# A first stage reordered by image groups, and a wavelet synthesis whose two coarse sums are kept 128 columns wide

**Profiler page.** How to read it: one execution, slowest core, us unless ns; L and a number is a source line. 1 busy time by engine, 2 the same in 40 slices (tenths; PEclk the granted TensorE clock), 3 DMA queues, 4 the chain that set the end, 5 groups by cost and what they waited for, 6 DMA issues and landing times.

```text
span 548.5 us, 13246 instructions
## 1 busy us (share of the span) xinstructions
PE 496.5 (91%) x4494; PEld 415.7 (76%) x4494; DVE 392.4 (72%) x700; ACT 325.5 (59%) x516; POOL 331.6 (60%) x462
## 2 busy tenths in 40 slices
PE   1992888999999999999999998998888999999996
PEld 1691666877787778777877776786567989999996
DVE  6596445675887688768877785786669777777765
ACT  1200223267776677677766777676577676787771
POOL 8130223257877686778777766865366675766761
PEclk9996889999999999999999999999789999999999
DMA  8600015348666857685767876667123444454421
GB/s 245 204 2 0 1 29 88 59 69 131 115 119 106 136 104 120 103 133 105 125 106 143 130 125 100 115 106 203 63 79 135 156 154 144 152 179 168 154 88 39
DMA packets 75375, 62.17 MB, mean 113 GB/s; under 512 B 7312, under 2 KB 70848, under 8 KB 75328
## 3 DMA queue, kind: packets, MB, share of 16 engines
q1 hardware_dynamic: 74480, 61.37, 51.8%
q10 hardware_dynamic: 848, 0.19, 0.2%
HBM read 23.52 MB, written 4.19 MB: 51 GB/s over the span
## 4 chain that ended last, share of the span: by engine, by line
PE 76%; DVE 7%; ACT 5%; issue 5%; DVEq 2%; POOL 2%; SPq 1%; DMA 0%; POOLq 0%; ACTq 0%
PE PO L1425 8%; PE PM L1506 5%; PE PM L1310 4%; PE S L1402 4%; PE S L1375 4%; PE S L1310 4%; PE S L1311 4%; PE S L1312 4%; PE PM L1312 4%; PE PM L1311 4%; PE S L1356 3%; PE PO L1310 3%; PE PO L1311 3%; PE PO L1312 3%; PE S L1371 3%
## 5 line engine op out<-in xcount | busy, mean ns | idle before, releaser
L499 POOL TENSOR_SCALAR_AFFINE_SELECT PT<-PT 128x512 f32<-128x512 f32 x128 | 78.4, 636 | 64.1 <-ACT PT L803 64.1
L803 ACT ACTIVATE PT<-S 128x1536 f32<-128x1536 f32 x64 | 92.7, 1448 | 8.7 <-PE S L1406 7.9
L1122 DVE TENSOR_REDUCE mx<-S 128x4 f32<-128x1024 f32 x64 | 76.7, 1199 | 27.8 <-PE S L1375 27.8
L1425 PE MATMUL PO<-PT,Va 128*32 128x256 f32 (+1 forms) x1024 | 56.2, 338 | 5.3 <-POOL PT L499 5.3
L457 POOL TENSOR_TENSOR QR<-QF,QB 128x512 f32<-128x512 f32 x32 | 37.0, 1157 | 37.7 <-ACT QB L760 37.3
L1098 DVE RECIPROCAL SC<-SC 128x256 f32<-128x256 f32 x32 | 55.6, 1737 | 0.2
L1425 PEld LDWEIGHTS PO<-PT,Va 128*32 128x32 f32 x1024 | 27.4, 110 | 27.7 <-issue 8.5
L1125 DVE TENSOR_REDUCE mx<-S 128x4 f32<-128x512 f32 x64 | 43.4, 679 | 5.7 <-PE S L1391 5.7
L781 ACT COPY OS<-PO 128x512 f32<-128x512 f32 x32 | 18.7, 586 | 40.6 <-PE PO L1425 40.6
L1402 PE MATMUL S<-QK 98*128 98x256 bf16 x256 | 39.6, 278 | 3.5 <-DMA QK<-mB 2.5
L1310 PE MATMUL PM<-xTH,w1H 128*128 128x256 f32 x128 | 38.9, 304 | 3.9 <-DVE xTL L1106 3.6
(11 more groups left out here) (204 smaller groups left out, 1517.3 us busy)
## 6 DMA issues: line engine op xcount, KB each, us to landing
QK<-QB SPq DMA_DIRECT2D x192, 128.0 KB, 3.9
farena<-in_wx SPq DMA_DIRECT2D x16, 515.0 KB, 3.9
farena<-in_wx SPq DMA_DIRECT2D x16, 512.0 KB, 3.7
hN<-in_x SPq DMA_DIRECT2D x8, 512.0 KB, 9.2
AU<-OS SPq DMA_DIRECT2D x32, 128.0 KB, 3.9
SC<-OS SPq DMA_DIRECT2D x32, 128.0 KB, 3.6
out_h<-fin SPq DMA_DIRECT2D x15, 256.0 KB, 2.1
QK<-mB SPq DMA_DIRECT2D x64, 4.0 KB
```

The costliest lines, as they stand in the source:

```text
L499: pool.affine_select(out=v, in_=v, compare_op=ALU.is_ge, fill=0.0, base=0, pattern=[[0, GH], [1, P]], channel_multiplier=-1).then_inc(s_se ...
L803: nc.scalar.activation(PT[:, g, :], S2[:, :], ACT.Exp, scale=float(D) ** -0.5).then_inc(s_exp, 1)
L1122: dve.tensor_reduce(m[:, 1, :], S1[:, 0:1024].rearrange("p (h q) -> p h q", h=GH), AX, ALU.max).then_inc(s_mx, 1)
L1425: ins = mm(dst, vb[:, kt, h, :, :].rearrange("p d c -> p (d c)"), pr, start=(kt == 0), stop=(kt == 1), skip_group_check=True)
```

**Old kernel.**

| | us |
|---|---|
| median of 3 runs | 552.38 |
| profiled execution, its own time | 550.26 |
| profiled execution, span of the trace | 548.5 |
| TensorE busy in the span | 496.5 (91%) |
| VectorE busy in the span | 392.4 (72%) |
| ScalarE busy in the span | 325.5 (59%) |
| GpSimd busy in the span | 331.6 (60%) |

**Task.**

```python
for _ in range(LEVEL):                        # LEVEL = 3
    cur, h, v, d = _dwt2(cur)
    details.append((h, v, d))
aw = sigmoid(cur.reshape(B, -1) @ Wa + ba)
rec = cur * aw[:, :, None]
for (h, v, d), (Wd, bd) in zip(reversed(details), det_params):
    flat = jnp.stack([h, v, d], axis=1).reshape(B, -1)
    w = softmax(flat @ Wd + bd, axis=-1)
    rec = _idwt2(rec, h * w[:, 0], v * w[:, 1], d * w[:, 2])   # w broadcast over the band
h = rec
h = h + attention(layernorm(h))               # 16 heads of 16, causal
h = h + ffn(layernorm(h))                     # expert chosen per image
```

**Modification.** The selection rows of each level wait for their own constants alone, and not for all 21. The three fills with ones (two of the attention's K ring, one of the V tile) go from GpSimd to ScalarE, and GpSimd's `w1L` subtraction waits for the third mixing matrix. TensorE runs 4 matmuls on a constant before the first stage and 14 more behind the logits. VectorE computes the mixing matrices for images 0 to 3, expands two, and then computes those of images 4 to 15. In the synthesis the sums of 4 and 8 columns go to a PSUM region of their own, 128 columns wide; ScalarE copies that region, and VectorE adds it to the pair sums before the addition that it did before. `SYNTH` spreads the images otherwise.

```diff
 WD_AT = [0, 3 * LW[0], 3 * (LW[0] + LW[1]), 3 * sum(LW)]
 XC_W = 2 * (128 + 64 + 32)
 NJ, CB = 10, 8
-SYNTH = (2, 2, 2, 3, 3, 4)
+SYNTH = (2, 3, 3, 3, 3, 2)
 ARENA = 16960
 WX_W = CH * FF + FT * E + FT + CH
 
...
         assert cur[0] <= ARENA
 
         Y1S = [OS[:, b, 0, :] for b in range(2)]
+        Y2S = [OS[:, b, 1, 0:128] for b in range(2)]
         w1_sb = PT[:, 1, :].rearrange("p (c o e) -> p c o e", c=CH, o=3)
         PROD = PT[:, 0, :].rearrange("p (n m b s) -> p n m b s", n=B, m=4, b=8)
         qf, qr = flat4(QF), flat4(QR)
...
                      src.rearrange("p (j b o) -> p j b o", j=js, o=1).to_broadcast([P, js, 32, 4]))]
 
         def y_bank(n):
-            return (S2[:, 0:512], S2[:, 512:1024])[n % 2], (S2[:, 1024:1280], PO[:, 0:E])[n % 2]
+            pair = (S2[:, 1024:1408], PO[:, 0:384])[n % 2]
+            return (S2[:, 0:512], S2[:, 512:1024])[n % 2], pair[:, 0:E], pair[:, E:384]
 
         def unit_ok(u):
             return not isinstance(u, int) or 0 <= u < UNITS
...
                                    pattern=[[-1, P]], channel_multiplier=1).then_inc(s_cst, 1)
             pool.affine_select(out=maskb[:, :], in_=maskb[:, :], compare_op=ALU.is_ge, fill=BIG, base=0,
                                pattern=[[-1, P]], channel_multiplier=1).then_inc(s_cst, 1)
-            pool.wait_ge(s_cst, CONSTANTS)
-            pool.memset(KP[KQ:P, 0:2, :, :], 1.0).then_inc(s_ones, 1)
-            pool.wait_ge(s_ones, 1)
-            pool.memset(KP[KQ:P, 2:RING, :, :], 1.0).then_inc(s_ones, 1)
-            pool.wait_ge(s_ones, 2)
-            pool.memset(Va[:, :, :, :, :, 1], 1.0).then_inc(s_ones, 1)
 
             def slot(u, n, k, lap):
                 w, odd = u + 4, k % 2
...
                                        pattern=[[0, GH], [1, P]], channel_multiplier=-1).then_inc(s_sel, 1)
 
             pool.wait_ge(s_w1, 1)
+            pool.wait_ge(s_gx, 3)
             pool.tensor_tensor(w1L[:, :, :, :], w1_sb, w1H[:, :, :, :], ALU.subtract).then_inc(s_w1, 1)
             prologue(pool, nothing, slot)
             def router(part_, step):
...
 
             act.wait_ge(s_wts, 16 * (4 + 2 * UPI))
             nc.scalar.copy(w1H[:, :, :, :], w1_sb).then_inc(s_w1, 1)
+            act.wait_ge(s_cst, 4)
+            one = half[:, 0:1].rearrange("p (a b c) -> p a b c", a=1, b=1)
+            for r in range(0, RING, 2):
+                nc.scalar.activation(KP[KQ:P, r:r + 2, :, :], one[KQ:P].to_broadcast([P - KQ, 2, HU, S]), ACT.Identity,
+                                     bias=1.0, scale=0.0).then_inc(s_ones, 1)
+            nc.scalar.activation(Va[:, :, :, :, :, 1].rearrange("p b t h d -> p (b t h) d"),
+                                 half[:, 0:1].rearrange("p (a b) -> p a b", a=1).to_broadcast([P, 2 * TT * H, D]),
+                                 ACT.Identity, bias=1.0, scale=0.0).then_inc(s_ones, 1)
             act.wait_ge(s_z, 1)
             nc.scalar.activation(ez, z, ACT.Exp).then_inc(s_ez, 1)
 
...
 
                 act.wait_ge(s_y, n + 1)
                 need(act, s_h0, n - 1)
-                nc.scalar.copy(Y1S[n % 2], y_bank(n)[1]).then_inc(s_y1, 1)
+                nc.scalar.copy(Y2S[n % 2], y_bank(n)[2]).then_inc(s_y1, 1)
 
             def slot(u, n, k, lap):
                 w, odd = u + 4, k % 2
...
                 dve.tensor_scalar(m[:, 2], d[:, :, 1, :], -1.0, None, ALU.mult)
                 dve.drain()
                 dve.sem_inc(s_combo, 1)
-                if l == 2:
-                    dve.wait_ge(s_cst, CONSTANTS)
+                dve.wait_ge(s_cst, (18, 10, 6)[l])
                 lo, hi = (ROWS[l][:, h, :, :].rearrange("p t (i s e) -> p (t i) s e", s=2, e=4 >> (2 - l)) for h in range(2))
                 dve.tensor_copy(hi[:, :, 0, :], lo[:, :, 0, :])
                 dve.tensor_scalar(hi[:, :, 1, :], lo[:, :, 1, :], -1.0, None, ALU.mult)
...
                 dve.sem_inc(s_rows, 1)
 
 
+            dve.wait_ge(s_cst, CONSTANTS)
             dve.tensor_reduce(MJ, ident[:, :].rearrange("p (i b) -> p i b", b=8), AX, ALU.add)
             dve.tensor_reduce(MC, ident[:, :].rearrange("p (i b) -> p b i", b=8), AX, ALU.add)
             dve.drain()
...
             dve.drain()
             tt_(CF[:, :, 1:4, 1], coarse, CF[:, :, 1:4, 0], ALU.subtract)
             dve.drain()
-            for m in range(4):
-                tt_(PROD[:, :, m, :, :], CF[:, :, m:m + 1, :].to_broadcast([P, B, 8, 3]),
-                    DK[:, m:m + 1, :, :].to_broadcast([P, B, 8, 3]), ALU.mult)
-            dve.drain()
-            dve.tensor_reduce(G8, PROD, AX, ALU.add)
-            dve.drain()
+            def mixing(n0, n1):
+
+                for m in range(4):
+                    tt_(PROD[:, n0:n1, m, :, :], CF[:, n0:n1, m:m + 1, :].to_broadcast([P, n1 - n0, 8, 3]),
+                        DK[:, m:m + 1, :, :].to_broadcast([P, n1 - n0, 8, 3]), ALU.mult)
+                dve.drain()
+                dve.tensor_reduce(G8[:, n0:n1], PROD[:, n0:n1], AX, ALU.add)
+                dve.drain()
 
             def expand(n):
 
...
                 if n == 2:
                     dve.wait_ge(s_bvw, 1)
                     tt_(bp_sb[:, :], bp_sb[:, :], S1[:, 0:E], ALU.add).then_inc(s_bpv, 1)
-                if n + 1 < B:
+                if 0 < n < B - 1:
                     expand(n + 1)
                 dve.wait_ge(s_y, n + 1)
                 dve.wait_ge(s_y1, n + 1)
+                tt_(Y1S[n % 2].rearrange("p (c e) -> p c e", e=2), y_bank(n)[1].rearrange("p (c e) -> p c e", e=2),
+                    Y2S[n % 2].rearrange("p (c o) -> p c o", o=1).to_broadcast([P, 128, 2]), ALU.add)
+                dve.drain()
                 tt_(hN[:, n * TT:(n + 1) * TT, :].rearrange("p t (c e) -> p (t c) e", e=2),
                     y_bank(n)[0].rearrange("p (c e) -> p c e", e=2),
                     Y1S[n % 2].rearrange("p (c o) -> p c o", o=1).to_broadcast([P, E, 2]), ALU.add).then_inc(s_h0, 1)
...
                 dve.tensor_reduce(m[:, 0, :],
                                   S1[:, 1024:1536].rearrange("p (h q) -> p h q", h=GH), AX, ALU.max).then_inc(s_mx, 1)
 
+            mixing(0, 4)
             expand(0)
+            expand(1)
+            mixing(4, B)
             prologue(dve, synth, slot)
 
             def router(part_, step):
...
                 return mm(out_, pick_w(wl), pick_x(xh), start=False, stop=stop)
 
 
-            pe.wait_ge(s_cst, CONSTANTS)
+            def keep_busy(count, dst):
+
+                for _ in range(count):
+                    mm(dst, half[:, 0:1].to_broadcast([P, P]), half[:, 0:1].to_broadcast([P, S]), start=True, stop=True)
+
+            pe.wait_ge(s_cst, 4)
+            keep_busy(4, PM[:, 0:S])
             for i in range(12):
                 tt, (l, var) = i // 6, LEVELS[i % 6]
                 bank, w, k = wpx_bank(i), LVL[l][1], BLK * LVL[l][0]
...
             ins.then_inc(s_logit, 1)
             pe.wait_ge(s_diag, 1)
             mm(PM[:, 0:B * NJ], ONES[0:nk, :], QS[0:nk, :], start=True, stop=True).then_inc(s_zps, 1)
+            keep_busy(14, S1[:, 1024:1024 + S])
+            pe.wait_ge(s_cst, CONSTANTS)
 
             def synth(n):
 
...
                         ins = mm(S1[:, 0:E], bv_col[:, c:c + 1].to_broadcast([P, P]), wp_sb[:, c, :],
                                  start=(c == 0), stop=(c == UPI - 1))
                     ins.then_inc(s_bvw, 1)
-                y0, y1 = y_bank(n)
+                y0, y1, y2 = y_bank(n)
                 gx = GX[n % 2]
                 pe.wait_ge(s_gx, n + 1)
                 need(pe, s_h0, n - 1)
                 for tt in range(TT):
                     mm(y0[:, tt * E:(tt + 1) * E], gx[:, 0:P], h_row(n, tt), start=True, stop=True)
-                mm(y1, gx[:, P:2 * P], XC[:, n, 0:256], start=True, stop=False)
-                mm(y1, gx[:, 2 * P:3 * P], XC[:, n, 256:384].rearrange("p (c o) -> p c o", o=1).to_broadcast([P, 128, 2]),
-                   start=False, stop=False)
-                mm(y1, gx[:, 3 * P:4 * P], XC[:, n, 384:448].rearrange("p (c o) -> p c o", o=1).to_broadcast([P, 64, 4]),
+                mm(y1, gx[:, P:2 * P], XC[:, n, 0:256], start=True, stop=True)
+                mm(y2, gx[:, 2 * P:3 * P], XC[:, n, 256:384], start=True, stop=False)
+                mm(y2, gx[:, 3 * P:4 * P], XC[:, n, 384:448].rearrange("p (c o) -> p c o", o=1).to_broadcast([P, 64, 2]),
                    start=False, stop=True).then_inc(s_y, 1)
 
             def scores_late(v, kv, lap, g):
```

**After the run.** The edit saved 1.4% of the run time.

The kernel after takes 543.51 us (median of 4 runs, 541.46 to 544.54) against 550.69 us for the kernel before in the same series; the ratio is 0.9859, with a 95% interval of 0.9817 to 0.9901. The profiled execution took 542.82 us, its span 541.0 us against 548.5.

A forecast was written before the change was run, and what follows sets the result against it. Up to about 112 us a serial path from selection rows to syntheses was taken to set the end. The terms 10 + 2.3 + 1.5 + 2 - 1 made about 15 us saved: 537 us, range 532 to 543.

The forecast's parts named there:

- the first stage: Selection rows, weight expansion: rows ready about 7 us sooner, expansion some 3 us shorter, contraction near 17 not 27.5: 10 us.
- the mixing matrices: Before the syntheses: 1.96 + 1.75 us become a quarter plus overheads for the first four images, 2.3 us sooner.
- the first two syntheses at the higher clock: First two syntheses ran at the lower clock; warmed they save about 1.5 us net.
- the narrower sums: Syntheses: TensorE sheds 6.9 us over 16 images, VectorE gains an addition of some 0.4 us each; 2 us counted.
- a delayed subtraction: The shifted GpSimd subtraction may hold VectorE and cost 1 us.
- The 3 us: Weight expansion: TensorE at its higher clock saves some 3 us (0.85 us against 0.43 for the same matmul).
- The contraction: After the weight expansion: stays 14.14 us long but starts near 17 instead of 27.5 us.
- Fills moved off GpSimd: First stage: VectorE's copy of selection rows took 3.62 us beside GpSimd's fill, against 0.23 us without one.
- The strongest way to be slower: Low-clock warming delays first synthesis 6 us; additions (8), subtraction (4) on path; first stage gains only 10: about 560 us; chance 0.02.

The follow-up runs named there:

- the first stage's part of the change alone: Kernel before with only waits by level for the selection rows, fills with ones on ScalarE and the 4 warming matmuls: 547.52 us, ratio 0.9933.

**Why the prediction was right in direction and twice too large.**

It said faster, 537 us in a range of 532 to 543; the kernel became 7.2 us faster (543.51 against 550.69, ratio 0.9859, 0.9817 to 0.9901), half of the 15 us forecast and half a microsecond above the range. In the profiles the gain comes from the path in front of the steady loop: 3.45 us from the first stage, where 10 were forecast, 2.41 us from the mixing matrices (2.3), 2.1 us from the first two syntheses at the higher clock (1.5), and a loss of 0.7 us from the second synthesis to the last, where the narrower sums less a delayed subtraction were to gain 1. The forecast's terms add up to 14.8 us, the lead at the end of the syntheses is 7.3; of the missing 7.5 us, 6.55 are the first stage's.

**The main cause of the shortfall: TensorE did much of the expansion at its lower clock.** The forecast said that the last selection rows would be ready about 7 us sooner and that TensorE at its higher clock would save another 3 us of the weight expansion, so that the contraction starts near 17 us. The first part was nearly right: the first wide matmul started 6.07 us sooner (11.25 against 17.32 us). The second was the step that failed: from there to the contraction it took 12.80 us where it had taken 10.18. Two instructions of 384 columns take 1.28 us at the lower clock (1.2 GHz) and 0.65 at the higher (2.4 GHz). The kernel before came to the higher clock near 21 us and stayed there; the kernel after came to it near 16 us, when the wide matmuls of the first half were done (5.42 us for them and not 4.56), and lost it again between 20 and 24 us (7.38 us for the second half and not 5.62). Together that is 2.62 us of the lead given back where 3 were to be saved. With 4 more matmuls on a constant, put where TensorE waits for selection rows, the clock stayed high over the whole expansion, the contraction started at 19.01 us and the kernel took 539.32 us; with all 128 rows of the array in use as well, it was 18.41 us and 536.32 us, the time that was forecast. More work and less time: waits for rows or copies out of PSUM cannot do that. Of the 7 us between 24.05 and the 17 forecast the clock thus accounts for 5 to 6; the rest no run recovered.

**What the clock hangs on.** The 3 us were counted as if the clock followed from the instructions, with 4 matmuls on a constant ahead to bring it. It does not: four profiles with the same expansion, one of them without the warming matmuls, started the contraction at 24.05, 22.91, 21.41 and 21.39 us, and the one without them was no later than the others. What went ahead of a fall was a wait of TensorE (0.94, 1.03 and 1.64 us in three profiles) or, with no wait recorded, the matmuls of 32 and 64 rows (the fall at 20 us in the kernel after, and one at 19 us with the first stage's part of the change alone); of a rise, a stretch of unbroken work. But in the other two of those four profiles the same narrow matmuls were followed by no fall, and the clock stayed low in the kernel after from 1.36 to 16 us under nearly unbroken work. That the row count lifts it is not shown: in the kernel before, with all rows in use, it rose at the same place in the profile, and the contraction gained 0.74 us, 0.40 of it in the second half of the expansion, which is at the higher clock either way; the median fell by 2.2 us all the same (548.71 against 550.9). Why the same instructions get different histories stays open. The Trainium skill, "TensorE: Matmul & The Clock Gate", under "What's actually happening", calls the lower clock the default, "and activity releases the throttle"; the falls after waits and the gain by filling them agree, the low clock under nearly unbroken work until 16 us and the fall at 20 us without a recorded wait do not. Its warning, under "Seeing it yourself", that the recorded clock events are not to be trusted fully agrees too: the record says 1.00 at 14 us, where the durations show the lower level.

**The contraction** was said to stay 14.14 us: it did.

**Fills moved off GpSimd.** VectorE's row copy was to fall from 3.62 us to 0.23; it took 0.31. The Trainium skill, "SBUF — State Buffer", section "Who interferes with whom", has GpSimd share a port pair with VectorE's fast copies, which block or are blocked for a whole instruction, and with VectorE's operations on two SBUF inputs where the GpSimd instruction reads SBUF; the trace agrees, and shows the price of the other move too: while the subtraction that the change delays on GpSimd ran (52.19 to 55.67 us), VectorE's expansion of a mixing matrix (line 1046) took 1.71 us where it takes 0.69, which is the 1 us that was forecast.

**Mixing by groups** was to bring the first synthesis 2.3 us sooner: 2.41.

**The first two syntheses at the higher clock** were to save 1.5 us: from the first expanded mixing matrix to the end of the second image's last addition (its join) it took 9.64 us before and 7.51 after, 2.1 less. With both sets of warming matmuls left out, the first two syntheses took 7.15 us from their first matmul to that join and not 5.98, so 1.2 us of it is the warming.

**The narrowed sums** were counted at 2 us of the 6.9 that TensorE sheds. From the second join to the last it took 50.45 us before and 51.14 after, so nothing came of them. With the old sums put back and the rest of the change kept, the 16 syntheses took 56.02 us against 57.12, and 56.57 against 57.96 with all rows in use. What is clear of the spread in this is the first two images: 5.07 us to the second join in both profiles with the old sums, 5.98 in all four with the narrow ones and the warming. From there to the last join it took 50.95 and 51.50 us with the old sums and 50.97 to 52.61 with the narrow ones, which overlap. The forecast saw the mechanism, an addition of 0.42 us on VectorE between the sum and the release of its bank, and still put TensorE's saving higher. The medians (541.03 against 543.51, 537.88 against 538.45) go the same way, but their runs overlap.

**The strongest way to be slower** began with 14 warming matmuls (on a constant, behind the gates' logits) at the low clock: they ran at the high one (6.26 us for 28 instructions) and ended before the first matrices were ready. Beyond that 1.2 us they gave nothing that the total shows: without these and the 4 in front the kernel took 543.41 us.

**What to carry to other kernels.**

A saving that is counted at TensorE's higher clock needs that clock shown in the stretch where it will run, and in more than one profile; here it was worth 2.4 to 5 us of the contraction's start (19.01 us with the clock held, 21.39 to 24.05 in four profiles without). When an engine's work is brought forward, look at what then separates its pieces: four matmuls on a constant in the waits paid four microseconds, while four in front and fourteen behind the logits paid nothing that the total shows. And work taken off TensorE by giving VectorE a step between a result and the release of its buffer is no gain where VectorE sets the pace: it cost 0.91 us over the first two images.

**What the runs showed that was not expected.**

The same first stage, with or without 4 matmuls ahead of it, ran with four different histories of the clock, 2.7 us apart at its end (21.39 to 24.05 us). TensorE's weight loads waited at changes of the row count between matmuls (0.23 us where it goes from 64 to 128 in the kernel before); with all rows in use the second half of the expansion took 5.22 us and not 5.62, though its matmuls had as many columns. Code that was the same took different times in different profiles: the 16 syntheses as they were before took 58.56 us from the first matmul to the last join, and 56.48 in the run that changed only the expansion's rows. The granted clock's column reads 1.00 before its first recorded change, whatever the level is.
